# A graph layer on one core: gathers of GpSimd tied to VectorE's additions

**Profile.** How to read it: one execution, slowest core, us unless ns; L and a number is a source line. 1 busy time by engine, 2 the same in 40 slices (tenths; PEclk the granted TensorE clock), 3 DMA queues, 4 the chain that set the end, 5 groups by cost and what they waited for, 6 DMA issues and landing times.

```text
span 1139.1 us, 32681 instructions
## 1 busy us (share of the span) xinstructions
PE 951.6 (84%) x6713; PEld 844.3 (74%) x6713; DVE 886.9 (78%) x3020; ACT 643.0 (56%) x1472; POOL 847.5 (74%) x846
## 2 busy tenths in 40 slices
PE   3788888888888888888888888888888888888887
PEld 1477777777777877777777777777877777777777
DVE  6777887778788877878887788778877877787773
ACT  2656655555556566556655565555556555655551
POOL 7777777777777777777777777777777777777750
PEclk9799999999999999999999999999999999999999
DMA  5211111112211111111112111112121121122110
GB/s 154 82 52 57 57 55 55 53 53 58 58 55 57 57 55 55 56 55 55 55 56 56 55 55 55 56 53 58 55 58 53 56 55 55 53 58 58 53 45 15
DMA packets 46935, 65.25 MB, mean 57 GB/s; under 512 B 15434, under 2 KB 33222, under 8 KB 46902
## 3 DMA queue, kind: packets, MB, share of 16 engines
q0 software_dynamic: 26592, 54.51, 16.9%
q10 hardware_dynamic: 14032, 6.35, 2.0%
q1 hardware_dynamic: 6278, 4.05, 1.3%
HBM read 61.65 MB, written 3.20 MB: 57 GB/s over the span
## 4 chain that ended last, share of the span: by engine, by line
POOL 45%; issue 19%; DMA 14%; PE 6%; ACT 6%; DVE 5%; ACTq 3%; DVEq 2%; POOLq 1%; SPq 0%
POOL raw L381 45%; DMA raw<-x,src 14%; ACT ring L453 5%; PE agg_ps L782 3%; DVE rows L586 2%; PE win_ps L774 2%; ACTq L287 1%; DVE ring L687 1%; POOLq L380 1%; DVEq L586 1%; ACT rows L431 0%; DVEq L687 0%; ACTq L453 0%; ACTq L431 0%; DVE hot L590 0%
## 5 line engine op out<-in xcount | busy, mean ns | idle before, releaser
L381 POOL DMA_INDIRECT raw<-x,src x831 | 845.7, 1018 | 253.4 <-issue 227.7
L782 PEld LDWEIGHTS agg_ps<-ring,w 128*128 128x128 f32 x4018 | 559.0, 191 | 106.8 <-issue 67.7
L782 PE MATMUL agg_ps<-ring,w 128*128 (+1 forms) x4018 | 575.5, 276 | 50.2 <-ACT agg_sb L468 48.2
L774 PE MATMUL win_ps<-hot,rows 128*128 128x480 f32 x1662 | 559.3, 424 | 1.2 <-DVE rows L586 1.2
L453 ACT COPY ring<-win_ps 128x451 f32 x831 | 464.0, 558 | 114.2 <-ACT ring L453 43.5
L590 DVE TENSOR_SCALAR hot<-iota,key_f 128x480 fp32r<-128x480 f16 x831 | 395.1, 476 | 0.0
L431 ACT CAST rows<-raw 128x256 fp32r (+3 forms) x440 | 173.0, 394 | 354.2 <-DMA raw<-x,src 340.3
L687 DVE TENSOR_TENSOR ring<-ring,win_ps 128x41 f32 x831 | 187.2, 225 | 192.2 <-ACT ring L453 171.2
L774 PEld LDWEIGHTS win_ps<-hot,rows 128*128 128x128 f32 x1662 | 258.6, 193 | 6.0 <-DVE rows L586 1.3
L586 DVE TENSOR_TENSOR rows<-raw,rows 128x256 fp32r<-128x256 f32 (+1 forms) x440 | 178.6, 406 | 23.9 <-issue 20.9
L769 PE MATMUL win_ps<-hot_node,hot_type 128*128 128x12 bf16 x831 | 87.3, 172 | 115.0 <-DVE ring L687 109.1
(11 more groups left out here) (70 smaller groups left out, 175.2 us busy)
## 6 DMA issues: line engine op xcount, KB each, us to landing
raw<-x,src POOLq DMA_INDIRECT x831, 2.5
out<-out_sb ACTq DMA_DIRECT2D x48, 64.0 KB
x_blk<-x ACTq DMA_DIRECT2D x47, 64.0 KB
w<-relation_w SPq DMA_DIRECT2D x8, 320.0 KB
w<-dst_main SPq DMA_DIRECT2D x1, 415.0 KB
w<-type_main SPq DMA_DIRECT2D x1, 415.0 KB
src<-src_main SPq DMA_DIRECT2D x1, 406.5 KB
loop<-loop_w SPq DMA_DIRECT2D x1, 64.0 KB, 4.0
```

What stands on the lines that cost most here:

```text
L381: pool.indirect_dma_start(raw[:, t % RAW], None, x, bass.IndirectOffsetOnAxis(ap=src[:, t:t + 1], axis=0)).then_inc(gathered[k], 16)
L774: ins = nc.tensor.matmul(banks[bank_of(k)][:, 0:R * WIN], rows[:, k, part, :], hot[:, hot_of(k)], start=False, stop=(part == PARTS - 1), s ...
L782: ins = nc.tensor.matmul(agg_ps[:], w[:, r, :], ring[:, r, bass.ds(seg, BLOCK)], start=(r == 0), stop=(r == COLS - 1))
```

**Starting point.**

| | before |
|---|---|
| time, median of three runs | 1139.88 us |
| the profiled execution's own time | 1141.01 us |
| its span | 1139.1 us |
| TensorE busy | 951.6 us (84%) |
| VectorE (DVE) busy | 886.9 us (78%) |
| GpSimd (POOL) busy | 847.5 us (74%) |
| ScalarE (ACT) busy | 643.0 us (56%) |
| granted TensorE clock, mean | 0.991 |

**Task.**

```python
deg = maximum(segment_sum(ones, dst, 6250), 1.0)
norm = deg ** -0.5
seg = dst * 40 + edge_type                      # N, E, D, R = 6250, 106250, 128, 40
S = segment_sum(x[src], seg, 6250 * 40).reshape(6250, 40, 128)
cnt = segment_sum(ones, seg, 6250 * 40).reshape(6250, 40)
agg = einsum('nrd,rdf->nf', S, relation_weights) + cnt @ rFeatures
h = agg * norm[:, None]
h = relu(h + h @ loop_weight)
out = layernorm(x + h)
```

**Change tried.** The gather of tile t, from t = 17 on, also waits until `added` has reached t - 12, so until the addition of tile t - 13 is done.

```diff
 RAW = 2 * TPB
 GROUPS = -(-TPB // 2)
 HIGH_AHEAD = 4
+NEAR = 12
 LOW_AHEAD = 3
...
                 if t >= RAW:
                     pool.wait_ge(low_done, group_of(t - RAW) + 1)
+                if t >= TPB:
+                    pool.wait_ge(added, t - NEAR)
                 pool.indirect_dma_start(
                     raw[:, t % RAW], None, x, bass.IndirectOffsetOnAxis(ap=src[:, t:t + 1], axis=0)).then_inc(gathered[k], 16)
```

**Predicted.** GpSimd's row of gathers was taken to bound the kernel: 1139.9 us plus 3.2 at the start plus 1 for the steady stretch gave 1144 us, 8 times in 10 between 1141 and 1150.

**After the run.** Run time went up by 2.4%.

The kernel became slower: 1165.99 us median (1163.36 to 1167.52) against 1137.78 us for the kernel before in the same comparison, a ratio of 1.0241 with a 95% interval of 1.0226 to 1.0256. That is 28 us more, where 4 us were forecast.

The account below looks back on a forecast made before the run.

Parts of the forecast that it names:

- GpSimd bounds the kernel and each delay put into its gathers moves the end: Whole kernel: gathers with 0.30 us gaps fill about 1097 of 1139 us; delays move the end one for one.
- A third wait is free as such: Ahead of each gather: the gap is 0.30 us with no wait and with two, so a met third costs nothing.
- The rival of 10 to 20 ns for each wait: On each gather: a third wait costs 10 to 20 ns, giving 1152 to 1160 us; no separate chance stated.
- seldom binds; I give 1 us for the whole kernel: Steady stretch: gather t rarely has to wait for addition t - 13; 1 us in all.
- 0.5 us of room: Mid-kernel, tile 13 of a block: gathered at 603.37, could start at 602.87, about 0.5 us left.
- the 4.5 us given for that loop: Steady stretch: gather through addition to the gather four later takes about 4.5 us; four gathers take at least 5.0.
- At the start the wait binds by 3.2 us, which reach the end: Gather t = 17: the fifth addition ends at 28.65, so it starts at 28.95 instead of 25.72, 3.2 us late.
- never gives it back: After the start: GpSimd had used this early lead and never regains it, so 3.2 us reach the end.
- The way to no slowdown, gathers that get shorter by 4 ns: Later gathers: less interference cuts the 1018 ns mean by 4 ns, giving 1140 us; no separate chance stated.

Follow-up runs that it names:

- run 12: Not a run: in "used to run 12 gathers" run is a verb, and 12 counts the gathers GpSimd's sequencer was ahead of the engine.

**Why the prediction was wrong.**

The main cause: GpSimd's sequencer used to run 12 gathers (16.1 us in the median) ahead of the engine, and the new wait, for VectorE's addition of tile t - 13, holds it back until about one gather is left in the queue (1.8 us). Delays that 12 queued gathers had covered then stop the engine that bounds the kernel. The trace has 20.4 us more idle time ahead of the gathers and 6.3 us more time in them.

- **GpSimd bounds the kernel and each delay put into its gathers moves the end.** Right in the main: the last gather starts 26.7 us later, and the span grew by 25.2 us (1139.1 to 1164.3).
- **A third wait is free as such.** Right. With the same wait for tile t - 17 the kernel took 1138.89 us against 1139.88 for the kernel before, and no gap was above 0.31 us. The rival of 10 to 20 ns for each wait falls with it, though the time that it gave (1152 to 1160 us) was nearer.
- **In the steady stretch the wait "seldom binds; I give 1 us for the whole kernel".** This step failed. In its place stand about 23 us: 5.5 us of small gaps, 11.2 us at stalls of the sequencer and 6.3 us in longer gathers.
  - It checked one gather from the middle of the kernel before, tile 13 of its block, and found 0.5 us of room, as it took the usual gap of 0.30 us between two gathers for the time from an addition to a gather. That gap stands between gathers that are already queued. From the end of the addition through the sequencer to the start it is 0.80 us (619.77 to 620.57 in the changed kernel). The addition had ended at 602.57, plus 0.80 is 603.37, the very time at which that gather started: no room at all. In the changed kernel 21 gathers at tile 13 of a block were held, and with two other gaps this made 5.5 us. That so few gaps stand elsewhere fits the forecast that the loop through the engines leaves room inside a block; the 4.5 us given for that loop were not measured.
  - It tested whether the data were there when the engine wanted the gather, and not when the sequencer wanted to pass the wait. At every 97th gather the sequencer takes 2.9 us, in the kernel before too (135.10 to 138.01 us, 13 us ahead of that gather's start), where the queue covered it. In the changed kernel eight such stalls left 11.2 us of gaps. With the wait left out for the six gathers at each stall, 48 of 814, these gaps went and the kernel took 1153.69 us, 12.3 us less. And with a wait for GpSimd's own gather t - 3 in place of VectorE's additions it took 1159.65 us, with 13.8 us in the same eight places: this part needs a short queue, not a late VectorE.
  - The gathers themselves became longer by 6.3 us, which the sum did not have. The gathers at positions 13, 14 and 15 of the blocks hold 5.6 us of it (146.7 to 152.3 us in sum, from tile 34 on). They stayed at 145.0 us with one tile more of distance. Gathers do take longer beside VectorE: in the kernel before, the 75 gathers from tile 34 on during which none of VectorE's one-hot operations (L590) ran took 941 to 950 ns, the other 722 took 1025 ns in the mean. But the time that gathers shared with these operations did not grow (283.9 us before, 281.2 us after), so where the 6.3 us come from stays open. The Trainium skill, "SBUF — State Buffer", section "SBUF: two separate sides", says that GpSimd can't write the descriptors of its DMAs while VectorE runs an operation in a two-port mode. No run here shows that this is it.
- **At the start the wait binds by 3.2 us, which reach the end.** The mechanism was right and the size nearly so: the gap ahead of gather 17 grew by 3.8 us, most of the 0.6 us more being again 0.80 against 0.30. Whether it "never gives it back" stays open: with the wait from tile 34 on, that gap was gone, but the last gather of the trace started no earlier (1127.1 us against 1127.2), while the median time was 1.4 us lower, 1164.63 us.
- **The way to no slowdown, gathers that get shorter by 4 ns.** Not in the changed kernel, where their mean rose from 1018 to 1025 ns. With the wait for tile t - 14 and t - 17 it was 1015 and 1014 ns, worth 2 to 3 us.
- **One tile decides.** With the wait for tile t - 14 the kernel took 1141.44 us (1.0019 of before). The forecast of 1144 us would have missed that kernel by less than 3 us: the reasoning gave the wait some 0.5 us of room more than it had, and no room for the stalls.

**What to carry to other kernels.**

The new wait on GpSimd, which here works through a queue of 12 gathers, acted twice: on the data, and on how far the sequencer may run ahead. Ask both questions of a wait on an engine that has work queued. Read from the trace how long before its instruction a wait is passed (here the sequencer's row of waits against the row of the gathers) and treat that lead as a reserve which a new, nearer wait spends. Take the cost of a wait that binds from a row where the engine really waited, not from the back-to-back gap (here 0.80 us and not 0.30). Where the room left comes out near nothing, try one tile more of distance: here it gave back about 25 of the 28 us.

**What the runs showed of the hardware.**

- GpSimd's sequencer ran 12 indirect DMAs ahead of the engine and no farther: in 741 of 757 cases exactly 12.
- At every 97th gather (113, 210, ... 792) it took 2.90 to 2.91 us before and 2.93 us after between two waits, and 2.93 us also with a wait for its own gather t - 3. It goes by gathers, not by time or by waits: the stalls lie 126.6 to 129.9 us apart before and 130.0 to 132.1 us after, at the same tiles, with 797 waits and with 814. What it is was not found. One gather near the start took 2.49 us instead of 0.95, tile 15 in six of the seven kernels and tile 14 in the one with six waits left out at each stall; that it belongs to the series is not shown.
- A gap between two gathers is 0.30 us with none, two or three semaphore conditions when they are met early. When the last one is met late, the gather starts 0.80 us after the end of VectorE's addition.
- A gather beside none of VectorE's one-hot operations took 941 to 950 ns in the kernel before, the others 1025 ns in the mean.
